# Channel product moved behind the time product: x as the stationary operand, the bias as a low-rank term beside a 64-row pass

## The chip, the cores and the metric

The kernel runs on one core of one Trainium2 chip. The metric is the device time of one execution in microseconds (us), from the first to the last instruction of the program. In the text a "pair" is two batch elements of 64 channels each, which fill the 128 partitions; a "group" is four pairs. TensorE is written PE, VectorE DVE, ScalarE ACT, GpSimd POOL and SyncE SP.

## The reference

```python
x = x + L0(x)   # einsum('bct,bcd->bdt', x, W0[subject_b]) + bias[subject_b][:, None]
x = x + L1(x)   # x @ W_base.T + scaling[e] * ((x @ Wt.T) @ A[e].T) @ B_w[e].T @ Wp.T
x = x + L2(x)   # einsum('bct,bcd->bdt', x, W2[condition_b])
x = x + L3(x)   # x @ W.T + scalings[a] * (x @ A3[a].T) @ Bm[a].T
```

x is 128 batch elements of 64 channels by 512 time steps, in fp32. L0 and L2 mix the 64 channels of one element, with a matrix chosen by its subject (8) and its condition (of 200). L1 and L3 mix the 512 time steps, with a matrix common to all and a low-rank part chosen by one of 4 and one of 8 adapters, each of rank 16. So for each element the whole is: a channel matrix L, a bias column beta, a common time matrix N13 = (I + W_base.T)(I + W.T), and a low-rank time part U R, picked by the two adapters.

## The kernel before, in words

A preamble computes from the weights what all elements share: N13 (512x512) split into a high and a low part in the fp32r format, a table of the rows R of all 32 adapter combinations (stored to DRAM, to be gathered from there), a table of the columns U, the table of the subjects' matrices, and the gathered matrices of the conditions.

Then 16 groups of four pairs follow. For each group the channel matrices of the four pairs are made on PE (`channel_products`) and brought out of PSUM by DVE (`evacuate_l`), and beta with them (`bias_times_w2` on POOL, `beta_product` on PE). For pair t:

- `y_product` (L361): four fp32 matmuls of 128 columns with x as the stationary operand and the pair's channel matrix moving. It gives the channel product transposed, time on the partitions.
- DVE adds beta out of PSUM (`y_plus_beta`, L701), ACT rounds it to the high part (L511) and DVE subtracts for the low part (`y_lo`, L559).
- PE: four matmuls of 256 columns with U stationary (L402, tile z_ps), then twelve of 512 columns with y stationary and N13 moving (L413).
- The z chain makes from z_ps the stationary operand of the low-rank pass: ACT copies the halves crosswise (zx, L531 and L532), DVE adds (zw, L758), POOL adds (zs, L842) and masks (zm, L844), ACT rounds (z_hi, L544), DVE subtracts (z_lo, L559).
- PE: two matmuls of 512 columns with R moving, z_hi (L426) and z_lo (L427) stationary. ACT copies the output out (L516) and SP stores it.

Each engine runs its own list, in the order in which it is written, and waits on semaphores; the middle twelve groups are a hardware loop on each engine. Two lookups go through registers: ACT reads the subjects of a pair two groups ahead (`load_subjects`, L448), DVE the adapter combinations (`load_combos`, L711), both by value_load from SBUF at the head of a pair's work. On ACT the work for pair t in the loop is: register loads, zx, copy of the output before, y high, z_hi, the pair's two subject matrices (`pair_w0`, L454). After z_hi these two copies and the register loads of the next pair follow, and then the wait for z_ps. POOL also gathers R by an indirect DMA (L815) for a pair one group ahead, and copies the index column for it (L811).

## Time and profile before

| | |
|---|---|
| median of 3 runs | 383.39 us (383.2 to 383.55) |
| profiled execution | span 383.3 us from the first to the last instruction, which is its own time |
| PE busy | 353.8 us (92%) |
| DVE busy | 270.9 us (71%) |
| ACT busy | 184.8 us (48%) |
| POOL busy | 163.6 us (43%) |
| granted TensorE clock | 2.4 GHz over the whole stage of the groups |

Read it so: the preamble lasts until about 56 us, where the first pair's z matmuls begin; the 64 pairs take the rest, and PE is nearly always busy there. How close the other engines are to setting the pace cannot be read from their busy shares, since much of their work stands in chains of short steps with waits.

### The profile page before, as it was taken

To read this page: it belongs to the slowest core of one execution; us is meant where nothing else is said; L and a number is where in the kernel's file an instruction comes from. 1 tells how busy PE (TensorE), PEld (TensorE's weight loads), DVE (VectorE), ACT (ScalarE), POOL (GpSimd) and SP (SyncE) were. 2 spreads that over 40 slices of the span, in tenths; PEclk is the share of its full clock that TensorE was granted. 3 is DMA by queue.
4 is the path that set the end of the run, shared out by engine and by line. 5 is a ranking of instruction groups with operands and counts; after the bars stand their busy time and mean duration, and the time that the engine had idled before them with its cause. 6 is when DMAs were issued, how large, how long until landed. Compare 5 with 4: busy or idle time off the path is not lost.

```text
span 383.3 us, 7678 instructions
## 1 busy us (share of the span) xinstructions
PE 353.8 (92%) x1918; PEld 292.3 (76%) x1918; DVE 270.9 (71%) x571; ACT 184.8 (48%) x502; POOL 163.6 (43%) x284
## 2 busy tenths in 40 slices
PE   7699399899999999999999999999999999999995
PEld 6466257787878787878787887878787878788883
DVE  2583578777777878777777777777778787777541
ACT  1032734655545455545363656554454555454442
POOL 1110604445454645444546454454546454444410
PEclk9899799999999999999999999999999999999999
DMA  5998981382838373645547373727372746364311
GB/s 168 312 326 278 331 273 56 114 245 83 248 110 229 106 217 135 202 126 187 168 135 221 96 236 108 244 82 246 109 246 86 213 139 211 117 198 132 118 69 62
DMA packets 46881, 66.94 MB, mean 175 GB/s; under 512 B 22024, under 2 KB 22672, under 8 KB 46608
## 3 DMA queue, kind: packets, MB, share of 16 engines
q1 hardware_dynamic: 39920, 47.46, 39.7%
q0 software_dynamic: 5264, 18.88, 15.2%
q10 hardware_dynamic: 1680, 0.40, 0.5%
q8 instruction: 7, 0.11, 0.1%
q14 instruction: 10, 0.08, 0.1%
HBM read 45.23 MB, written 21.50 MB: 174 GB/s over the span
## 4 chain that ended last, share of the span: by engine, by line
PE 66%; DVE 14%; ACT 6%; issue 5%; DMA 3%; ACTq 3%; DVEq 1%; SPq 0%; POOLq 0%; POOL 0%
PE bank L413 34%; PE bank L361 11%; PE bank L402 9%; DVE y_sb L559 8%; PE bank L426 3%; DMA n_sb<-w3t 3%; PE bank L427 3%; DVE y_f L701 3%; ACTq L448 3%; ACT y_sb L511 2%; ACT zx L532 2%; PE bank L330 1%; PE bank L310 1%; PE bank L342 1%; ACT z_hi L544 1%
## 5 line engine op out<-in xcount | busy, mean ns | idle before, releaser
L413 PE MATMUL bank<-n,y_sb 128*128 128x512 f32 x768 | 188.9, 395 | 0.0
L413 PEld LDWEIGHTS bank<-n,y_sb 128*128 128x128 f32 x768 | 140.3, 188 | 28.1
L842 POOL TENSOR_TENSOR zs<-zw 128x128 f32<-128x128 f32 x64 | 29.5, 460 | 159.1 <-DVE zw L758 159.1
L531 ACT COPY zx<-bank 64x256 f32<-64x256 f32 x64 | 23.7, 370 | 132.8 <-PE bank L402 132.8
L758 DVE TENSOR_TENSOR zw<-bank,zx 128x256 f32<-128x256 f32 x64 | 27.2, 425 | 64.7 <-ACT zx L532 64.4
L815 POOL DMA_INDIRECT r_sb<-r_table,r_at x64 | 65.0, 1016 | 11.4 <-issue 2.8
L559 DVE TENSOR_TENSOR y_sb<-y_f,y_sb 128x512 fp32r<-128x512 f32 x64 | 65.3, 1021 | 0.0
L402 PEld LDWEIGHTS bank<-y_sb,u_sb 128*128 128x128 f32 x256 | 37.8, 188 | 24.0 <-issue 16.3
L402 PE MATMUL bank<-y_sb,u_sb 128*128 128x256 f32 x256 | 42.4, 287 | 13.2 <-DVE y_sb L559 13.1
L511 ACT CAST y_sb<-y_f 128x512 fp32r<-128x512 f32 x64 | 39.8, 621 | 20.7 <-DVE y_f L701 20.7
L717 DVE CAST u_sb<-u_table 128x256 fp32r x128 | 48.3, 420 | 0.0
L701 DVE TENSOR_TENSOR y_f<-bank,beta_sb 128x512 f32<-128x512 f32 x64 | 43.5, 680 | 1.5 <-PE bank L361 1.5
L516 ACT COPY late<-bank 128x512 f32<-128x512 f32 x64 | 37.5, 586 | 2.7 <-PE bank L427 1.1
L361 PEld LDWEIGHTS bank<-l_sb,x_sb 128*128 128x128 f32 x256 | 33.0, 191 | 2.5 <-issue 1.0
L361 PEld LDWEIGHTS bank<-l_sb,late 128*128 128x128 f32 x256 | 33.0, 191 | 1.9
L361 PE MATMUL bank<-l_sb,late 128*128 128x128 f32 x256 | 33.7, 275 | 0.0
L361 PE MATMUL bank<-l_sb,x_sb 128*128 128x128 f32 x256 | 33.7, 275 | 0.0
L844 POOL TENSOR_TENSOR zm<-zs,own_half 128x128 f32<-128x128 f32 x64 | 30.8, 482 | 5.0
L454 ACT CAST w_b<-w_table 128x64 fp32r x128 | 24.7, 240 | 13.3 <-issue 13.3
L426 PE MATMUL bank<-r_sb,z_hi 128*128 128x512 f32 x64 | 30.6, 477 | 0.5 <-DVE z_lo L559 0.5
L559 DVE TENSOR_TENSOR z_lo<-zm,z_hi 128x128 fp32r<-128x128 f32 x64 | 18.7, 293 | 15.7 <-ACT z_hi L544 15.7
L689 DVE TENSOR_REDUCE l_sb<-bank 64x128 f32<-64x256 f32 x64 | 26.7, 417 | 1.4 <-PE bank L342 1.0
(88 smaller groups left out, 330.2 us busy)
## 6 DMA issues: line engine op xcount, KB each, us to landing
out<-late SPq DMA_DIRECT2D x64, 256.0 KB, 2.0
x_sb<-x SPq DMA_DIRECT2D x8, 1024.0 KB
late<-x SPq DMA_DIRECT2D x8, 1024.0 KB
w_f<-w_batch SPq DMA_DIRECT2D x32, 128.0 KB, 6.5
r_table<-u_table SPq DMA_DIRECT2D x2, 1024.0 KB, 6.2
w_batch<-late SPq DMA_DIRECT2D x1, 1792.0 KB, 11.8
wpt_sb<-wpt SPq DMA_DIRECT2D x2, 512.0 KB, 6.0
n_sb<-w3t SPq DMA_DIRECT2D x1, 1024.0 KB, 11.7
```

The source lines that it names most:

```text
L361: last = nc.tensor.matmul(yt_ps[j % 2][:, cols(k)], x_sb[parity][:, j, cols(k)], l_sb[parity][:, j, :], start=True, stop=True)
L402: last = nc.tensor.matmul(z_ps[even][:, 0:256], u_sb[even][:, k, :, :, :].rearrange("p h b r -> p (h b r)"), y_sb[even][:, k, :, :].rearra ...
L413: nc.tensor.matmul(out_ps[even][:, :], y_sb[even][:, k, yp, :], n13[:, k, np_, :], start=(k == 0 and yp == 0 and np_ == 0), stop=False)
L426: nc.tensor.matmul(out_ps[even][:, :], z_hi[even][:, :], r_sb[parity * GP + j][:, :], start=False, stop=False)
L511: nc.scalar.copy(y_sb[even][:, :, 0, :], y_f[even][:, :, :]).then_inc(y_hi_ready, 1)
L516: nc.scalar.copy(out_sb[slot], out_ps[even][:, :]).then_inc(out_copied, 1)
L559: return nc.vector.tensor_tensor(out_lo, value, hi.bitcast(f32), ALU.subtract)
L701: nc.vector.tensor_tensor(y_f[j % 2][:, :, :], yt_ps[j % 2][:, :].rearrange("p (k n) -> p k n", k=KT), beta_sb[parity][:, j:j + 1, :].to_b ...
L717: nc.vector.tensor_copy(u_sb[even][:, :, :, b, :], u_table[:, bass.ds(combos[b], 1), :, :, :].rearrange("p o k h r -> p (o k) h r")).then_ ...
L815: nc.gpsimd.indirect_dma_start(r_sb[parity * GP + j][:, :].bitcast(f32), None, r_table_rows, bass.IndirectOffsetOnAxis(ap=r_at[j][:, 0:1], ...
L842: nc.gpsimd.tensor_tensor(zs[even][:, :], zw[even][:, 0:128], zw[even][:, 128:256], ALU.add).then_inc(zs_ready, 1)
L844: nc.gpsimd.tensor_tensor(zm[even][:, :], zs[even][:, :], own_half[:, :], ALU.mult).then_inc(zm_ready, 1)
```

## The change

The order of the two products is turned round. PE now multiplies x (transposed on the host, split by ACT and DVE into high and low parts `x_hl`) by N13 and by U R first, into a tile `g_ps`; ACT and DVE split the result out of PSUM (`g_high`, `g_low`) into `g_hl`, and three matmuls of 512 columns with the pair's channel matrix stationary (`l_hl`, split as well) give the output. The bias enters as a product of beta and the column sums of the time matrix: `bias_and_l_product` issues one matmul with `beta_rows` stationary and `sum_sb` moving, both in partitions 64 to 127 (6 rows of them filled for each pair, the rest zero), right behind the low R pass, whose operands now stand in partitions 0 to 63 only. Beta and the column sums are computed for all pairs in the preamble, stored to DRAM and fetched back half a group at a time. In the loop `y_product`, `y_plus_beta`, `bias_times_w2`, `bw_high`, `bw_low`, `beta_product` and `evacuate_beta` are gone. The pairs are staggered: while PE works on g of pair t, z of pair t + 1 has been issued before it, and the output product of pair t - 1 comes after it.

The core of the diff (lists of PE, ACT and DVE in the loop):

```diff
-                    for k in range(KT):
-                        last = nc.tensor.matmul(z_ps[even][:, 0:256], ... y_sb ...)
-                    last.then_inc(z_done, 1)
-                    need(pe, out_copied, t - 1)
-                    ... 12 x matmul(out_ps[even][:, :], y_sb[even][:, k, yp, :], n13[:, k, np_, :])
-                    if j < 2: y_product(h, parity, j + 2, 0)
-                    need(pe, z_ready, t + 1)
-                    nc.tensor.matmul(out_ps[even][:, :], z_hi[even][:, :], r_sb[...], start=False, stop=False)
-                    nc.tensor.matmul(out_ps[even][:, :], z_lo[even][:, :], r_sb[...],
-                                     start=False, stop=True).then_inc(out_done, 1)
+                    if j < GP - 1 or before_end(h, 1):
+                        z_product(t + 1, 1 - even, (j + 1) % GP)
+                    need(pe, g_ready, t - 1)
+                    ... 12 x matmul(g_ps[even][:, :], x_hl[j][:, k, xp, :], n13[:, k, np_, :])
+                    need(pe, z_ready, t + 1)
+                    nc.tensor.matmul(g_ps[even][:, :], z_hi[even][:, :], r_sb[parity * GP + j], ...)
+                    nc.tensor.matmul(g_ps[even][:, :], z_lo[even][:, :], r_sb[parity * GP + j][0:64, :],
+                                     start=False, stop=True).then_inc(g_done, 1)
+                    if j:
+                        bias_and_l_product(t - 1, 1 - even, j - 1, parity, h)
+            def bias_and_l_product(t, even, j, parity, h):
+                need(pe, out_copied, t - 1)
+                nc.tensor.matmul(out_ps[even][:, :], beta_rows[j // 2][bias_tile, j % 2, :],
+                                 sum_sb[j // 2][bias_tile, j % 2, :], start=True, stop=False)
+                need(pe, g_ready, t + 1)
+                for lp, gp in ((0, 0), (0, 1), (1, 0)):
+                    last = nc.tensor.matmul(out_ps[even][:, :], l_hl[parity][:, lp, j, :], g_hl[even][:, gp, :],
+                                            start=False, stop=(lp == 1))
+                last.then_inc(out_done, 1)
 ACT, for each pair
-                    need(act, z_done, t + 1); 2 x zx copy; copy_out(t - 1); [bw_high | w2_high]; y_hi(t + 1)
-                    need(act, zm_ready, t + 1); z_hi; pair_w0(subjects_of_pair, parity, j)
+                    g_high(t - 1); copy_out(t - 2); z_swap(t + 1); x_high(t + 2)
+                    pair_w0(subjects_of_pair, parity, j)
+                    if j == 2 and before_end(h, 1): l_high(h + 1, 1 - parity)
+                    if j == 3 and before_end(h, 2): w2_high(h + 2, parity)
+                    z_high(t + 1)
 DVE, for each pair
-                    zw; y_plus_beta(t + 1); gather_u; z_lo; y_lo(t + 1); [evacuate_l, evacuate_beta | bw_low, w2_low]
+                    g_low(t - 1); gather_u(t + 2); z_sum(t + 1); x_low(t + 2)
+                    [evacuate_l | l_low, w2_low]; z_low(t + 1)
```

How the lists stand in the programs is shown for ACT and DVE. On ACT, in the hardware loop, from one pair's register loads (TENSOR_LOAD) to those of the next, the program before has:

```order
L448 TENSOR_LOAD subj_i
L448 ISA x3
L448 TENSOR_LOAD subj_i
L448 ISA x2
L46 ISA
L531 COPY zx<-bank 64x256
L532 COPY zx<-bank 64x256
L46 ISA
L516 COPY late<-bank 128x512
L46 REGISTER_ALU
L511 CAST y_sb<-y_f 128x4x128
L544 CAST z_hi<-zm 128x128
```

and the program of the change:

```order
L475 TENSOR_LOAD subj_i
L475 ISA x3
L475 TENSOR_LOAD subj_i
L475 ISA x2
L34 REGISTER_ALU
L510 CAST g_hl<-bank 128x512
L515 COPY out_sb<-bank 128x512
L34 REGISTER_ALU
L501 COPY zx<-bank 64x256
L502 COPY zx<-bank 64x256
L497 CAST x_hl<-x_f 128x4x128
L480 ISA
```

The two subject copies (L480) and then z_hi (L506) close the pair there. Two casts and copies of 512 columns now stand between the register loads and zx, and z_hi is the last instruction ahead of the next register loads, where before it had zx, the output copy and y high ahead of it and the subject copies behind it.

On DVE, in the same stretch, the program before has, from the sum of z (zw) to the low part of y:

```order
L758 TENSOR_TENSOR zw<-bank,zx 128x256
L701 TENSOR_TENSOR y_f<-bank,beta_sb 128x512
L717 ISA
L717 COPY u_sb<-u_table 128x8x32
L717 ISA
L717 COPY u_sb<-u_table 128x8x32
L559 TENSOR_TENSOR z_lo<-zm,z_hi 128x128
L559 TENSOR_TENSOR y_sb<-y_f,y_sb 128x4x128
```

and the program of the change, from the low part of g to the low part of z:

```order
L596 TENSOR_TENSOR g_hl<-bank,g_hl 128x512
L742 ISA
L742 COPY u_sb<-u_table 128x8x32
L742 ISA
L742 COPY u_sb<-u_table 128x8x32
L729 TENSOR_TENSOR zw<-bank,zx 128x256
L34 REGISTER_ALU
L596 TENSOR_TENSOR x_hl<-x_f,x_hl 128x4x128
L34 REGISTER_ALU
L712 TENSOR_REDUCE l_sb<-bank 64x2x64 x2
L596 TENSOR_TENSOR z_lo<-zm,z_hi 64x128
```

The 512-column subtraction that reads two SBUF tiles (x_hl) now stands directly behind zw, where before there was the sum out of PSUM and then the copies of U.

## Rows read from the trace of the kernel before

**Rows 1.** The page: busy time of each engine, share of the span, instructions.
```profile
PE 353.8 (92%) x1918; PEld 292.3 (76%) x1918; DVE 270.9 (71%) x571; ACT 184.8 (48%) x502; POOL 163.6 (43%) x284
```

**Rows 2.** Waits, 100 to 340 us: who waited for whom, us, times, longest.
```profile
ACT zx L531 <- PE bank L402: 100.8, 47, 3.1
PE bank L402 <- DVE y_sb L559: 10.9, 12, 0.9
...
SPq L254 <- ACT late L516: 184.0, 47, 5.5
```

**Rows 3.** The chain that ended last, 200 to 222 us: start, length, piece.
```profile
202.88 0.24 PE bank L342 x2
...
213.99 0.89 PE bank L361 x8
214.88 0.23 PE bank L426
...
215.35 0.47 PE bank L402 x4
215.82 2.79 PE bank L413 x12
```

**Rows 4.** Timeline, ACT's first zx and its last: start, length, instruction, idle before.
```profile
57.20 0.37 ACT L531 COPY zx<-bank 64x256 f32<-64x256 f32 x1 [0.79 <-PE bank L402]
...
375.41 0.37 ACT L531 COPY zx<-bank 64x256 f32<-64x256 f32 x1 [1.76 <-PE bank L402]
```

**Rows 5.** Timeline, DVE and POOL around the product of bias and matrices (208 to 210 us).
```profile
208.11 2.23 DVE L559 TENSOR_TENSOR y_sb<-y_f,y_sb 128x512 fp32r<-128x512 f32 x1
208.73 1.05 POOL L805 TENSOR_TENSOR bw_f<-w_f,bias_cols 128x512 f32<-128x512 f32 x1
...
209.72 0.66 POOL L811 COPY r_at<-r_rows 128x1 int32 x1
```

**Rows 6.** The first and the last of these instructions a pair earlier (203 us).
```profile
203.03 0.68 DVE L559 TENSOR_TENSOR y_sb<-y_f,y_sb 128x512 fp32r<-128x512 f32 x1
...
203.62 0.19 POOL L811 COPY r_at<-r_rows 128x1 int32 x1
```

**Rows 7.** Timeline of PE: the record of a single matmul of 512 columns.
```profile
61.37 0.40 PE L427 MATMUL bank<-r_sb,z_lo 128*128 128x512 f32 x1
```

**Rows 8.** Timeline, one pair from zx to z_hi (205 to 208 us).
```profile
205.22 0.37 ACT L531 COPY zx<-bank 64x256 f32<-64x256 f32 x1 [2.14 <-PE bank L402]
205.60 0.36 ACT L532 COPY zx<-bank 64x256 f32<-64x256 f32 x1
...
206.00 0.43 DVE L758 TENSOR_TENSOR zw<-bank,zx 128x256 f32<-128x256 f32 x1 [1.52 <-ACT zx L532]
...
206.50 0.46 POOL L842 TENSOR_TENSOR zs<-zw 128x128 f32<-128x128 f32 x1 [2.69 <-DVE zw L758]
...
207.04 0.50 POOL L844 TENSOR_TENSOR zm<-zs,own_half 128x128 f32<-128x128 f32 x1
207.05 0.63 ACT L511 CAST y_sb<-y_f 128x512 fp32r<-128x512 f32 x1 [0.48 <-DVE y_f L701]
...
207.58 0.29 ACT L544 CAST z_hi<-zm 128x128 fp32r<-128x128 f32 x1
```

**Rows 9.** Timeline of ACT where register loads directly follow z_hi.
```profile
60.30 0.30 ACT L544 CAST z_hi<-zm 128x128 fp32r<-128x128 f32 x1
61.46 0.24 ACT L454 CAST w_b<-w_table 128x64 fp32r x1 [0.86 <-issue]
```

**Rows 10.** Timeline of ACT: copy out of PSUM, then the next instruction.
```profile
69.63 0.59 ACT L516 COPY late<-bank 128x512 f32<-128x512 f32 x1
70.12 0.62 ACT L467 CAST bw_b<-bw_f 128x512 fp32r<-128x512 f32 x1
```

**Rows 11.** Timeline of DVE: evacuation of one part of the channel matrices.
```profile
45.57 0.85 DVE L689 TENSOR_REDUCE l_sb<-bank 64x128 f32<-64x256 f32 x2
```

**Rows 12.** Timeline of ACT: the first copy of an output and the last.
```profile
63.64 0.59 ACT L516 COPY late<-bank 128x512 f32<-128x512 f32 x1
...
379.17 0.58 ACT L516 COPY late<-bank 128x512 f32<-128x512 f32 x1 [1.15 <-PE bank L427]
```

More of the change, by code:

```diff
@@ L29 @@
 RB = 2 * RK
+RANKS = (E1 + E3) * RK
 R1_ROWS, Q3_ROWS = COMBOS * RK, E3 * RK
@@ L151, in build @@
+        beta_f = sb("beta_f", [B, C])
+        beta_sb = sb("beta_sb", [B, TERMS, 2 * C], f32r)
+        x_f = [sb(f"x_f{i}", [128, KT, 128]) for i in range(GP)]
+        x_hl_all = sb("x_hl", [128, GP, KT, 2, 128], f32r)
+        x_hl = [x_hl_all[:, i, :, :, :] for i in range(GP)]
         u_sb = [sb(f"u_sb{i}", [128, KT, 2, 2, RB], f32r) for i in range(2)]
@@ L156, in build @@
         z_hi = [sb(f"z_hi{i}", [128, 128], f32r) for i in range(2)]
-        z_lo = [sb(f"z_lo{i}", [128, 128], f32r) for i in range(2)]
-        out_sb = [late[:, 1, i, :] for i in range(GP)]
+        z_lo = [sb(f"z_lo{i}", [64, 128], f32r) for i in range(2)]
+        r_at = [sb(f"r_at{i}", [128, 1], i32) for i in range(GP)]
+        r_all = sb("r_sb", [128, 2 * GP, T], f32r)
+        r_sb = [r_all[:, i, :] for i in range(2 * GP)]
+        g_all = sb("g_hl", [128, 2, 2, T], f32r)
+        g_hl = [g_all[:, i, :, :] for i in range(2)]
@@ L246, in _ @@
             store_r_table(1, r_lo_ready, r_lo, q3_lo)
-            fetch_x(0, 0)
+            for j in range(2, GP):
+                fetch_x(j, j)
             fetch_w2(1, 1)
@@ new lines, in _ @@
+            pe.wait_ge(n13_ready, 1)
+            z_product(0, 0, 0)
+            channel_products(0, 0, 1)
+            pe.wait_ge(qn_ready, 1)
+            for k in range(KT):
+                pe.wait_ge(n13_ready, k + 1)
+                for part in range(2):
+                    nc.tensor.matmul(bank[7][:, :], ones_r[:, :], n13[:, k, part, :], start=(k == 0 and part == 0), stop=False)
+            nc.tensor.matmul(bank[7][:, :], pick_e[0:64, :], qn_sb[0:64, :], start=False, stop=False)
+            pe.wait_ge(pick_a_ready, 1)
@@ L392, in group @@
+            nc.tensor.matmul(bank[7][:, :], pick_a[:, :], q3_sb, start=False, stop=True).then_inc(sum_done, 1)
             def group(h, parity):
@@ L406, in group @@
-                    last.then_inc(z_done, 1)
-                    need(pe, out_copied, t - 1)
-                    for k in range(KT):
-                        if isinstance(h, int) and t == 0:
-                            pe.wait_ge(n13_ready, k + 1)
-                        for yp, np_ in ((0, 0), (0, 1), (1, 0)):
-                            nc.tensor.matmul(out_ps[even][:, :], y_sb[even][:, k, yp, :], n13[:, k, np_, :],
-                                             start=(k == 0 and yp == 0 and np_ == 0), stop=False)
+                        for xp, np_ in ((0, 0), (0, 1), (1, 0)):
+                            nc.tensor.matmul(g_ps[even][:, :], x_hl[j][:, k, xp, :], n13[:, k, np_, :],
+                                             start=(k == 0 and xp == 0 and np_ == 0), stop=False)
@@ L426, in group @@
[L426 to L428 removed]
             every_group(nc, EN.PE, group)
+            bias_and_l_product(PAIRS - 1, 1, GP - 1, 1, GROUPS - 1)
         @block.scalar
@@ L550, in group @@
                         pair_w0(subjects_of_pair, parity, j)
+                    if j == 2 and before_end(h, 1):
+                        l_high(h + 1, 1 - parity)
+                    if j == 3 and before_end(h, 2):
+                        w2_high(h + 2, parity)
+                    if more:
+                        z_high(t + 1, 1 - even)
             every_group(nc, EN.Activation, group)
-            copy_out(PAIRS - 1, 1, GP - 1, GROUPS - 1)
+            g_high(PAIRS - 1, 1)
+            copy_out(PAIRS - 2, 0, 2, GROUPS - 1)
+            copy_out(PAIRS - 1, 1, 3, GROUPS - 1)
         @block.vector
@@ new lines, in _ @@
+            z_sum(0, 0)
+            evacuate_l(0, 1)
+            add_prod(7)
+            l_low(0, 0)
+            w2_low(1, 1)
+            z_low(0, 0)
+            dve.wait_ge(part_ready, CHUNKS)
+            nc.vector.reduce_sum(beta_f[:, :], beta_part[:, :, :], axis=AXIS_X).then_inc(part_ready, 1)
+            dve.wait_ge(part_ready, CHUNKS + 1)
+            dve.wait_ge(place_ready, 5)
+            for half, mine in ((slice(0, C), in_even[:, 0:1]), (slice(C, 2 * C), place_f[:, 2:3])):
+                for term in range(2):
+                    nc.vector.tensor_scalar(beta_sb[:, term, half], beta_f[:, :], mine, None, ALU.mult).then_inc(beta_ready, 1)
```

707 lines of the change are left out of this document (394 added, 313 removed).

## Prediction, on record before the result

> **What bounds the kernel now.** I read the page first, for the busy shares: PE is busy for 92% of the span and nobody else for more than 71% [rows 1]. Then the waits of the middle of the run, to see whether PE is held up there: it waits only once in a group, 0.9 us, for DVE's y_sb, while ACT waits 2 us in the mean of every pair for PE's z [rows 2]. Then the chain that ended last, for what a pair costs on PE: z 0.47 us, N13 2.79 (twelve at 0.23), y 0.89, each of the two R passes 0.23; two channel products 0.24, in two pairs of four [rows 3]; the beta product, 512 columns as well, I put at 0.23 once a group. That is 0.47 + 2.79 + 0.89 + 0.46 + 0.12 + 0.06 = 4.79 us. The pace is that of zx from pair 0 to pair 63, 318.2 us over 63 pairs, 5.05 us [rows 4]. So PE is the bound, plus one stall of about 1 us in each group.
>
> The stall has a cause that matters below. In one pair of each group DVE's subtraction y_sb takes 2.23 us instead of 0.68 [rows 5, 6]: a POOL instruction on SBUF tiles (L805) runs from 208.73 to 209.78, and y_sb ends 0.56 us behind it, as if it had only begun then. The next POOL copy takes 0.66 us instead of 0.19 and ends just behind y_sb. So a DVE instruction with two SBUF inputs and a POOL instruction that reads SBUF run one after the other, and each can hold up the other.
>
> **The change, part by part.**
>
> PE's own work. Out go y (0.89) and beta (0.06); in come three L products of 512 columns (0.70 by the N13 row) and the bias matmul. If this and the low R pass share the array side by side, the pair costs 0.47 + 2.79 + 0.23 + 0.23 + 0.70 + 0.12 = 4.54 us; if they run one behind the other, 4.77. No row shows two 64-row matmuls. The bounds are 0 and 0.23 us for the added one; a third case, in which changing the shape of the tiles costs a drain each way, I bound by what the record of one 512-column matmul [rows 7] is longer than its spacing, 0.40 - 0.23 = 0.17, twice: 5.1. The stall of y_sb goes with L805. By PE alone the pace would be 4.54 to 5.1 us, against 5.05.
>
> The Trainium skill, TensorEngine Tiling (Array Packing), Key Properties, says both that different tiles run in parallel and that changing the tiling mode drains the engine. By the first half of this rule a pair would take 4.54 us, by the second up to 5.1. No row of before shows either.
>
> What the other engines do. Before, ACT had 2.14 us of idle time ahead of zx in the pair shown and DVE 1.52 ahead of zw [rows 8], and the register loads lay in it. In the new list I follow one turn of ACT, from z_hi of one pair to z_hi of the next, because each step waits for the one before on one engine or another:
> - z_hi to the next engine instruction, over two register loads: 1.16 us where the same stands in the trace [rows 9]; the loop form has one or two register operations more, for which I take 1.25 (an estimate; 1.16 is the lower bound). Before, this was hidden in the wait for z_ps.
> - g high 0.49 and the output copy 0.49, by the spacing behind a copy out of PSUM [rows 10].
> - the two zx and the hop to zw: 205.22 to 206.00, 0.78.
> - zw to zs 0.50, zs to zm 0.54, zm to z_hi 0.54 [rows 8].
> Sum 4.59 us: as much as PE's pair at its best. x high and, in some pairs, one more cast of 512 columns (0.53 each, from the cast's start to z_hi's in [rows 8]) and the two subject copies (0.24 each [rows 9]) come to 1.54 and fit into the 1.58 us from zw to z_hi.
>
> To that comes the collision. x high begins on ACT when zw begins on DVE (0.38 behind the second zx) and ends 0.63 later; x low on DVE, two SBUF inputs, 512 columns, is ready at 0.65 behind zw's start. POOL's zs lasts from 0.50 to 0.96. So x low waits until 0.96 and then holds POOL's zm, due at 1.04, until 1.52 (0.56, as y_sb behind L805). zm ends at about 1.95 instead of 1.54. The turn grows to about 5.04 us. Bounds: 4.59 if zm slips in first or nothing collides, 5.15 if zm begins only when x low has ended.
>
> Once a group, in the pair with j = 2, l_high stands on ACT ahead of z_hi and waits for DVE's evacuate_l: from 1.52 two reductions, 0.85 together [rows 11], to 2.37, then the cast, 0.53: z_hi at 2.93 instead of 2.0, 0.9 more. In the pair with j = 3, DVE has l_low and w2_low ahead of z_lo (1.2 us), which fits before the next g_low, since that waits for g_high 1.8 us behind z_hi. So a group takes 4 x 5.04 + 0.9 = 21.1 us, 5.27 a pair; with the slower loads I take 5.3. This exceeds PE's 4.54 to 4.77, and PE will stand idle for 0.5 to 0.8 us in each pair. The bias matmul's cost is then hidden in that idle time, in all but the drain case at its worst, which still gives 5.1.
>
> The dependence is closed: every step is behind the one before it, and being ahead on PE doesn't help. The two-pair stagger gives slack between z and R once, not in every turn.
>
> DMAs: x comes in 64 loads of 256 KB in place of 16 of 1 MB, plus four small ones a group for the bias and sums; SP waits for the output copies 184 us in 47 pairs [rows 2], 3.9 in each, and that idle time hides their issue; without it each issue would delay an output store.
>
> The preamble. It loses little: the beta and sum products add eight matmuls of 512 columns and two in fp32 (some 3.7 us by N13 rows and the fp32 ones at four times 0.23) on PE between the first z and the first g, while ACT has the same eight subject pairs with register loads in front of x high. I put the first z where it is now (ACT's first zx at 57.2 [rows 4]). But the first output comes later: before, its copy is at 63.6 [rows 12]; now the sums (4), two turns of ACT in which g(0) and g(1) are made, and L(0) with its hops (1.5) lie between z(0) and it: 57 + 4 + 2 x 5.3 + 1.5 = 73.
>
> The sum: first copy 73; 61 turns at 5.3, 323.3; the last two pairs, with no loads behind them, about 1; from the last copy's start to the end 4.1 as now (383.3 - 379.17). 401.4 us against the profiled 383.3, which equals the median 383.4 within 0.03%. The forecast is 401.
>
> **The rivals.**
> - *No collision* (it ends on the other side). If x low doesn't hold zm, the turn is 4.59, a group 4 x 4.59 + 1.1 = 19.5 (evacuate_l then ends at 2.1, z_hi at 2.7 instead of 1.58), 4.87 a pair: 73 + 297 + 5 = 375 us. It speaks against it that the rows show the collision in both directions [rows 5]. It decides from a turn below about 5.0. The page SBUF — State Buffer of the Trainium skill, Who interferes with whom, speaks for the collision: a DVE instruction with two SBUF inputs contends with a GpSimd one that reads SBUF, and whoever issued first holds the pair to the end. 10%.
> - *Register loads cost ACT nothing* (they are read ahead while ACT waits for zm): the turn falls to 3.8, PE is the bound at 4.54 or 4.77 a pair: 71 + 61 x 4.54 + 5 = 353 to 367 us. Against it: where loads follow z_hi in the trace, ACT is idle for 0.86 us [rows 9]. 12%.
> - *DVE becomes late too*: if z_lo, its two register loads and g_low do not fit behind z_hi in the pairs with evacuate_l and l_low, up to 1.5 us a group comes on top, 5.65 a pair: 73 + 345 + 5 = 423 us. DVE's work for a pair adds up to about 3.6 us and it loads registers while it computes; so 12%.
> - *The 64-row pair does not overlap, or drains*: under my forecast it changes nothing; if the loads cost nothing it moves that rival from 353 to 367 or, with drains, 387. It is in that rival's share.
>
> **How the numbers follow.** Forecast 64%, DVE late 12%, loads free 12%, no collision 10%, and 2% for a time that can't be told from before. What a measurement of this kernel can tell from no change is about 0.2%. Within the forecast the turn may be 5.15 to 5.4 and the preamble 4 us off either way, 389 to 411. The range that leaves out no more than two in ten goes from 370 (no collision, and the loads-free case only at its slow end) to 413 (part of DVE late). Slower: 64 + 12 = 76%; same 2%; faster 22%.
>
> **What would show it.** In the changed profile: PE busy below 90% in the middle with a wait for z_lo or g_lo of 0.5 us or more in nearly every pair; ACT idle by "issue" ahead of g_hl once a pair, about 0.9 us; zm on POOL at about 0.9 us instead of 0.50 and x_hl's subtraction at about 1.0 instead of 0.68; the pace 5.3 us. If zm stands at 0.46 to 0.50, the collision is wrong; if ACT waits for PE ahead of g_hl, the loop through ACT isn't the bound, and PE is.

## The result, and the profile after

| | before | after |
|---|---|---|
| median | 383.29 us (382.61 to 383.55, 4 runs) | 413.21 us (412.16 to 413.67, 4 runs) |
| ratio after / before, 95% interval | | 1.078 [1.076, 1.080] |
| profiled span | 383.3 us | 411.5 us |
| first copy of an output / last | 63.64 / 379.17 us [rows 12] | 78.41 / 408.38 us |
| zx to zx, pair 0 to pair 63 | 5.05 us [rows 4] | 5.35 us |

The change made the kernel 7.8% slower. The forecast was 401 us with a range up to 413: the direction and the chain that was forecast are there, and the time lies 0.2 us above the range, since two terms of the sum were too small and a third, the step from the profiled span to the time, was put at nothing.

The page of after, busy times (as [rows 1]) and the chain that ended last, by engine and by line ("q" is the engine's sequencer: register work and branches):

```profile
PE 376.9 (92%) x1670; PEld 270.7 (66%) x1670; DVE 254.5 (62%) x580; ACT 223.5 (54%) x568; POOL 181.4 (44%) x279
...
issue 19%; ACT 17%; DVE 16%; POOL 14%; ACTq 14%; PE 9%; DMA 5%; DVEq 5%; POOLq 0%
```

PE's busy share is 92% as before, of a longer span and with 248 matmuls fewer, so the share of the whole run alone tells nothing. The chain does: PE has 9% of it, and ACT, DVE, POOL, their sequencers and "issue" nearly all the rest. The waits of after from 120 to 360 us (as [rows 2]) give the places:

```profile
DVE g_hl L596 <- ACT g_hl L510: 57.0, 45, 1.7
ACT g_hl L510 <- issue: 41.8, 45, 1.5
ACT z_hi L506 <- POOL zm L921: 33.5, 33, 1.1
...
ACT l_hl L520 <- DVE l_sb L712: 16.3, 11, 1.5
...
PE bank L324 <- DVE x_hl L596: 7.5, 11, 0.9
...
PE bank L385 <- DVE l_sb L712: 6.7, 12, 0.6
```

ACT waits by "issue" ahead of g_hl in each of 45 pairs, 0.93 us in the mean: the two register loads. It waits for zm, 1.0 us in 33 pairs, where before it waited for PE's z; in this window it never waits for PE. PE waits in two places of a group only: ahead of channel products, for the channel matrices (L385), and ahead of z, for x low (L324).

A turn in which ACT has no once-a-group work, which the text below calls the plain turn, on ACT:

```profile
203.28 0.37 ACT L501 COPY zx<-bank 64x256 f32<-64x256 f32 x1
...
205.92 0.30 ACT L506 CAST z_hi<-zm 128x128 fp32r<-128x128 f32 x1 [0.96 <-POOL zm L921]
207.25 0.59 ACT L510 CAST g_hl<-bank 128x512 fp32r<-128x512 f32 x1 [1.03 <-issue]
```

The next zx is at 208.36: 5.08 us. The turn that starts there is one in a pair with j = 2; it is shown on all engines:

```profile
208.36 0.37 ACT L501 COPY zx<-bank 64x256 f32<-64x256 f32 x1
...
209.14 0.42 DVE L729 TENSOR_TENSOR zw<-bank,zx 128x256 f32<-128x256 f32 x1 [0.17 <-ACT zx L502]
...
209.71 0.46 POOL L919 TENSOR_TENSOR zs<-zw 128x128 f32<-128x128 f32 x1 [2.45 <-DVE zw L729]
209.78 0.93 DVE L596 TENSOR_TENSOR x_hl<-x_f,x_hl 128x512 fp32r<-128x512 f32 x1 [0.22 <-ACT x_hl L497]
...
210.24 0.79 POOL L921 TENSOR_TENSOR zm<-zs,own_half 128x128 f32<-128x128 f32 x1
...
210.64 0.85 DVE L712 TENSOR_REDUCE l_sb<-bank 64x128 f32<-64x256 f32 x2
...
211.52 0.62 ACT L520 CAST l_hl<-l_sb 128x512 fp32r<-128x512 f32 x1 [1.48 <-DVE l_sb L712]
...
212.05 0.29 ACT L506 CAST z_hi<-zm 128x128 fp32r<-128x128 f32 x1
...
212.78 0.59 ACT L510 CAST g_hl<-bank 128x512 fp32r<-128x512 f32 x1 [0.44 <-issue]
...
213.88 0.37 ACT L501 COPY zx<-bank 64x256 f32<-64x256 f32 x1
```

Read it from zx to zx, 5.52 us. x_hl on DVE takes 0.93 (0.87 in the plain turn) beside zs, where the subtraction of the same size in [rows 6] takes 0.68, and zm 0.79 instead of the 0.50 of [rows 8]: the collision. Then l_hl waits 1.48 us for the second reduction, and z_hi stands behind it: it comes 3.69 us behind zx, where in the plain turn it comes 2.64 behind. But from z_hi to g_hl it is only 0.73 us, against 1.33, so the turn is no more than 0.46 us longer than the plain 5.06. The turns of the loop, from zx to zx, are 5.0 to 5.1 twice in every group, 5.52 in the pair with j = 2, and 5.78 or 6.18 us in the pair with j = 3; mean over 40 pairs 5.40. That j = 3 pair, which begins with the zx at 213.88:

```profile
213.82 0.69 DVE L596 TENSOR_TENSOR g_hl<-bank,g_hl 128x512 fp32r<-128x512 f32 x1 [1.17 <-ACT g_hl L510]
...
214.83 0.42 DVE L729 TENSOR_TENSOR zw<-bank,zx 128x256 f32<-128x256 f32 x1
215.30 0.69 DVE L596 TENSOR_TENSOR x_hl<-x_f,x_hl 128x512 fp32r<-128x512 f32 x1
215.39 0.92 POOL L919 TENSOR_TENSOR zs<-zw 128x128 f32<-128x128 f32 x1 [3.00 <-DVE zw L729]
...
215.91 0.95 DVE L596 TENSOR_TENSOR l_hl<-l_sb,l_hl 128x512 fp32r<-128x512 f32 x1
216.39 0.79 POOL L921 TENSOR_TENSOR zm<-zs,own_half 128x128 f32<-128x128 f32 x1
...
216.78 0.95 DVE L596 TENSOR_TENSOR w_b<-w_f,w_b 128x512 fp32r<-128x512 f32 x1
...
217.22 0.30 ACT L506 CAST z_hi<-zm 128x128 fp32r<-128x128 f32 x1 [1.14 <-POOL zm L921]
```

DVE comes late into this turn. Its g_low begins at 213.82, 0.45 us behind the end of ACT's cast (212.78 + 0.59), because z_low of the turn before was late and DVE's own two register loads stand between; so zw begins 0.95 us behind zx instead of 0.78, and x_hl only 0.47 behind zw instead of 0.64. Now x_hl is ahead of zs. Three subtractions with two SBUF inputs each (x low, l_low, w2_low) and POOL's two steps take turns: x_hl holds zs, zs holds l_hl, l_hl holds zm, zm holds w_b. z_hi comes 1.83 us behind zs's start, where in [rows 8] it is 1.08.

PE where it doesn't wait, from one z to the next:

```profile
82.03 0.64 PE L324 MATMUL bank<-x_hl,u_sb 128*128 128x256 f32 x4
...
85.31 0.40 PE L449 MATMUL bank<-r_sb,z_hi 128*128 128x512 f32 x1
85.64 0.49 PE L450 MATMUL bank<-r_sb,z_lo 64*128 64x512 f32 x1
85.64 0.50 PE L401 MATMUL bank<-sum_sb,beta_rows 64*128 64x512 f32 x1
86.07 0.97 PE L407 MATMUL bank<-g_hl,l_hl 128*128 128x512 f32 x3
86.88 0.29 PE L324 MATMUL bank<-x_hl,u_sb 128*128 128x256 f32 x1
```

The two 64-row matmuls do start together, but z to z is 4.85 us, not 4.42 (4.54 without the channel products' 0.12). From high R to low R it is 0.33 instead of 0.23; the two side by side take 0.43 before the next matmul starts, where the forecast's first case had 0.23; the three L products take 0.81 instead of 0.70. Two matmuls in 128 rows, one behind the other, would be 0.46, so the overlap itself saves next to nothing. The six matmuls take 1.57 us; six at 0.23 would be 1.38.

And the preamble, DVE's list:

```profile
26.61 1.39 DVE L675 TENSOR_TENSOR l_sb<-l_sb,ident 64x512 f32<-64x512 f32 x2 [7.76 <-DMA l_sb<-w0t]
...
28.75 1.89 DVE L683 TENSOR_TENSOR u_table<-bank,out_sb 128x512 f32<-128x512 f32 x3
```

DVE waits 7.76 us for the subjects' matrices w0, and the sums from which R is made (L683, and a copy ahead of them) stand behind that wait. ACT's first zx is at 61.18 us, 4.0 later than before.

### The profile page after: what moved, and what is told of

The parts are those of the page before. It is cut to its first block, busy times and chain, and to the rows that moved or that the text cites. A ratio compares the mean times of both kernels' runs of the same rounds, so it can differ in the third digit from the quotient of the medians.

```text
span 411.5 us, 7738 instructions
## 1 busy us (share of the span) xinstructions
PE 376.9 (92%) x1670; PEld 270.7 (66%) x1670; DVE 254.5 (62%) x580; ACT 223.5 (54%) x568; POOL 181.4 (44%) x279
## 4 chain that ended last, share of the span: by engine, by line
issue 19%; ACT 17%; DVE 16%; POOL 14%; ACTq 14%; PE 9%; DMA 5%; DVEq 5%; POOLq 0%
ACTq L475 11%; POOL zm L921 8%; POOL zs L919 6%; DMA l_sb<-w0t 5%; DVE zw L729 4%; ACT out_sb L515 4%; DVEq L736 4%; PE bank L445 4%; ACT zx L502 4%; DVE l_sb L712 3%; ACT zx L501 3%; ACT x_hl L497 2%; ACT z_hi L506 2%; DVE u_sb L742 2%; DVE beta_part L748 1%
## 5 line engine op out<-in xcount | busy, mean ns | idle before, releaser
L445 PE MATMUL bank<-n,x_hl 128*128 128x512 f32 x768 | 189.7, 395 | 0.0
L445 PEld LDWEIGHTS bank<-n,x_hl 128*128 128x128 f32 x768 | 139.7, 188 | 29.6
L596 DVE TENSOR_TENSOR g_hl<-bank,g_hl 128x512 fp32r<-128x512 f32 x64 | 44.3, 692 | 79.8 <-ACT g_hl L510 78.4
L510 ACT CAST g_hl<-bank 128x512 fp32r<-128x512 f32 x64 | 37.5, 586 | 52.6 <-issue 49.0
L407 PE MATMUL bank<-g_hl,l_hl 128*128 128x512 f32 x192 | 62.0, 431 | 0.1
L596 DVE TENSOR_TENSOR x_hl<-x_f,x_hl 128x512 fp32r<-128x512 f32 x64 | 52.1, 814 | 9.5 <-ACT x_hl L497 8.8
L324 PE MATMUL bank<-x_hl,u_sb 128*128 128x256 f32 x256 | 43.2, 291 | 12.2 <-DVE x_hl L596 12.1
L506 ACT CAST z_hi<-zm 128x128 fp32r<-128x128 f32 x64 | 19.0, 297 | 56.2 <-POOL zm L921 56.2
L324 PEld LDWEIGHTS bank<-x_hl,u_sb 128*128 128x128 f32 x256 | 37.1, 190 | 18.4 <-issue 15.1
L497 ACT CAST x_hl<-x_f 128x512 fp32r<-128x512 f32 x64 | 39.7, 620 | 1.5
L515 ACT COPY out_sb<-bank 128x512 f32<-128x512 f32 x64 | 37.9, 592 | 1.8 <-PE bank L407 1.8
L480 ACT CAST w_b<-w_table 128x64 fp32r x128 | 24.7, 240 | 11.3 <-issue 11.3
```

The source lines that it names most:

```text
L324: last = nc.tensor.matmul(dst, lhs(k), rhs(k), start=(k == 0), stop=(k == KT - 1), **flags)
L407: last = nc.tensor.matmul(out_ps[even][:, :], l_hl[parity][:, lp, j, :], g_hl[even][:, gp, :], start=False, stop=(lp == 1))
L445: nc.tensor.matmul(g_ps[even][:, :], x_hl[j][:, k, xp, :], n13[:, k, np_, :], start=(k == 0 and xp == 0 and np_ == 0), stop=False)
L497: nc.scalar.copy(x_hl[j][:, :, 0, :], x_f[j][:, :, :]).then_inc(x_hi_ready, 1)
L515: nc.scalar.copy(out_sb[slot], out_ps[even][:, :]).then_inc(out_copied, 1)
L596: return nc.vector.tensor_tensor(out_lo, value, hi.bitcast(f32), ALU.subtract)
```

## The experiments

All are edits of the changed kernel; times are medians, ratios are against the kernel before on the same chip (382.9 to 383.6 us). "Turn" is zx to zx. The diffs are shortened: words stand in them for longer stretches of code.

**e1: the w0 wait behind R's sums (preamble, DVE).**

```diff
-            dve.wait_ge(loaded["w0"], 32); w0_f += ident (two adds)
             dve.wait_ge(qn_done, 1); qn_sb copy; r_f adds
+            dve.wait_ge(loaded["w0"], 32); w0_f += ident (two adds)
```

> Edit: on DVE in the preamble the wait for the subjects' matrices (w0, landed at 26.6 us in the changed kernel) and the two additions behind it go back behind qn and the four r_f, as in the kernel before. Theory P (this wait made the preamble of the change late: r_f at 28.8 us against 21.3 before): the first output copy comes 4 to 7 us earlier than 78.4, the time falls from 413 to 406 to 409. Rival Q (the preamble is late for another reason, ACT's register loads or DVE's chain ahead of x_hl): within 1.5 us of 413.

409.80 us, ratio 1.069 [1.067, 1.072]: 3.4 us less, just short of the theory's 406 to 409; the first output copy comes 3.65 us earlier, at 74.76. The adds are at 26.67, where the changed kernel has them at 26.61, with an idle time of 0.51 us instead of 7.76, R's sums run at 22 to 26 us, and the first zx is at 57.60 instead of 61.18. The rival, no change, is out. So the late start is this wait, and the forecast's "where it is now" (57.2) was what the other order would have given.

**e2: ACT's register loads behind x high.**

```diff
-                        subjects_of_pair = load_subjects(h + 2, j)     # head of the pair
                     ... g_high; copy_out; z_swap; x_high
+                        subjects_of_pair = load_subjects(h + 2, j)
                         pair_w0(subjects_of_pair, parity, j)
```

> Edit: in the loop ACT's two register loads of a pair stand behind the cast x_high instead of at the head of the pair, so that they run while ACT waits for POOL's mask. Theory A (the closed turn z_hi, ACT's register loads, g_hl, output copy, zx, zw, zs, zm, z_hi sets the pace of 5.40 us): the turn loses about 1.1 us and falls below PE's own 4.97 us a pair, the pace becomes 4.95 to 5.1 and the time 390 to 397. Theory B (PE's own list is the bound, the idle time of ACT costs nothing): 413, unchanged.

390.21 us, 1.019 [1.017, 1.021]: 23.0 us less from moving two register loads a pair, the largest single effect. Turn 4.98 over the run. ACT now has its idle time ahead of z_hi (58.0 us in 36 pairs, waiting for zm); and PE, from z to z, goes at 4.84, 4.85 + 0.24 and 4.86 + 0.23 us:

```profile
240.29 0.64 PE L324 MATMUL bank<-x_hl,u_sb 128*128 128x256 f32 x4
245.13 0.63 PE L324 MATMUL bank<-x_hl,u_sb 128*128 128x256 f32 x4
249.98 0.40 PE L385 MATMUL bank<-w_b 128*128 128x256 f32 x2
250.22 0.65 PE L324 MATMUL bank<-x_hl,u_sb 128*128 128x256 f32 x4
255.08 0.40 PE L385 MATMUL bank<-w_b 128*128 128x256 f32 x2
255.31 0.64 PE L324 MATMUL bank<-x_hl,u_sb 128*128 128x256 f32 x4
```

That is PE's own list without a wait, 4.96 in the mean of four pairs. With ACT's loads out of the turn PE is the bound, at 4.96 us.

**e3: x low behind z_low on DVE.**

```diff
-                    if later: x_low(t + 2, (j + 2) % GP)      # ahead of evacuate_l, l_low, w2_low, z_low
+                    if later: x_low(t + 2, (j + 2) % GP)      # last
```

> Edit: in the loop DVE's 512-column subtraction x_low stands behind z_low instead of directly behind zw; the register loads stay. Theory A with the collision at the shared SBUF port: zs and zm on POOL go back to 0.46 to 0.50 us, the turn shortens by about 0.45 us, pace 5.0 to 5.15, time 393 to 400. Rival (the collision lengthens POOL's instructions but is hidden elsewhere): 411 to 415. If x_hl is then late for PE's z matmuls, a wait of PE for x_hl shows in every pair and the gain is less than half.

394.69 us, 1.031 [1.028, 1.034]: 18.5 us less, loads in place. zm is back at its own time:

```profile
250.51 0.46 POOL L919 TENSOR_TENSOR zs<-zw 128x128 f32<-128x128 f32 x1 [2.13 <-DVE zw L729]
251.04 0.46 POOL L921 TENSOR_TENSOR zm<-zs,own_half 128x128 f32<-128x128 f32 x1
```

ACT now waits for PE ahead of g_hl (40.3 us in 43 pairs), and PE goes from z to z in 5.06, 5.15 and 5.07 us, near its own list with a short wait for the late x low. So either term, loads or collision, taken away alone brings the chain down to about PE's list; the loss needs both.

**e4: low R pass and bias matmul over all 128 rows.**

```diff
-z_lo = [64, 128];  matmul(g_ps, z_lo, r_sb[...][0:64, :])
+z_lo = [128, 128]; matmul(g_ps, z_lo, r_sb[...])
-matmul(out_ps, beta_rows[...][bias_tile, ...], sum_sb[...][bias_tile, ...])
+matmul(out_ps, beta_rows[...][:, ...], sum_sb[...][:, ...])
```

> Edit: the low R pass and the bias matmul use all 128 rows again (z_lo over 128 partitions; the bias tiles zero outside their 6 rows), one behind the other. In the trace of the change the stretch from the high R pass to the end of the output product takes 1.57 us for 6 matmuls that would take 1.40 at 0.23 each. Theory A (the turn through ACT, DVE and POOL sets the pace): PE's row spacings go to 0.23 and PE waits longer; the time stays within 3 us of 413. Theory B (PE is the bound): 0.17 to 0.2 us less in each pair, 400 to 403.

412.66 us, 1.077 [1.073, 1.081], where the change has 1.078: no difference. PE does its list faster and waits longer for x_hl (10.5 us in 12 pairs against 7.5 in 11). The cost of the tiles' shape is hidden here.

**e5: register loads moved on both engines** (e2, and on DVE load_combos behind zw, the copies of U behind x low).

```diff
-                        combos = load_combos(t + 2)            # head of DVE's pair
                     g_low(t - 1, 1 - even)
-                        gather_u(combos, t + 2, even)
                     z_sum(t + 1, 1 - even)
+                        combos = load_combos(t + 2)
                         x_low(t + 2, (j + 2) % GP)
+                        gather_u(combos, t + 2, even)
```

> Edit: ACT's register loads behind x_high as in e2, and DVE's register loads behind zw, with the copies of U moved behind x_low. Theory A: PE-bound, pace 4.95 to 5.05, time 388 to 395, no more than 3 us better than e2 alone unless DVE's loads took ACT's place in the turn. Theory B: 413.

411.66 us, 1.075 [1.072, 1.077]. Missed: nearly all of e2's gain is gone. The loads only changed whom they delay:

```profile
DVE x_hl L595 <- issue: 39.6, 34, 1.5
...
ACT l_hl L520 <- DVE l_sb L711: 21.8, 9, 2.5
...
PEld bank L324 <- DVE u_sb L741: 15.4, 11, 1.5
```

x low waits 1.2 us in each of 34 pairs for the loads, evacuate_l is that much later, ACT's l_high waits up to 2.5 us for it, and z_hi stands behind l_high. The copies of U, moved in the same edit, are late for PE as well (L324, the last line); no run separates the two. The collision is gone in e5, zs and zm are both at 0.46 us, and the time is no better for it.

**e6 and e7: a full rearrangement, in 128 and in 64 rows.** e6 is e1, e2, e4 and this list of DVE; e7 is the same without e4.

```diff
+ g_low, z_sum, evacuate_l, load_combos, z_low, x_low, gather_u, l_low, w2_low
```

> Edit: the w0 wait back behind r_f; ACT's register loads behind x_high; on DVE zw, evacuate_l, register loads, z_low, x_low, the copies of U, l_low, w2_low, in this order; the low R pass and the bias matmul over 128 rows. If all three causes (turn, collision, tile shapes) are as told, PE alone sets the pace: 4.77 to 4.85 us a pair, first output copy at 72 to 75, time 371 to 379, below the kernel before. If DVE's register loads enter the turn as they did in e5, 385 to 395.

> Edit: as e6, but with the 64-row low R pass beside the 64-row bias matmul of the change. With PE as the bound, the switch of tile shapes shows in full: theory C (two side by side in 64 rows cost more than two in 128 rows behind one another, about 0.2 us a pair in all): 9 to 13 us slower than e6. Rival (they pay off, as half a pass is saved): faster than e6 by up to 15 us.

385.38 us, 1.007 [1.004, 1.009], and 390.62 us, 1.020 [1.017, 1.023]. Both missed: e6 was expected at 371 to 379 us and lies in its rival's 385 to 395, and e7 was expected 9 to 13 us behind e6. Turn in the loop 4.92 and 5.01. Now that PE is near the bound, the rows count, but for less than expected: 5.2 us, 0.09 us in each pair; PE's own list differs by 4.96 - 4.79 = 0.17. About half of it is hidden, in e6, behind waits of PE for the copies of U, which stand last in DVE's list (22 waits, 0.45 us in the mean).

**e8: e1, e2 and e3 together.**

> Edit: the change with three moves alone: w0 wait back behind r_f, ACT's register loads behind x_high (e2), x_low behind z_low (e3); DVE's loads and everything else as in the change. If e2 and e3 each already reach PE's own list (about 4.97 us a pair), their sum gains nothing in the loop beyond it: pace 4.92 to 4.98, time 383 to 387. If something of the turn was still left in e2 (390) and e3 (395), no less than that.

391.95 us, 1.024 [1.021, 1.027]. Missed: e2 and e1 alone would add up to 386.8, so the late x low costs 5 us here. The two cures don't add, since either one alone comes near PE's list, and x low behind everything else makes PE's next z late: z to z is 5.06 and 5.15 in the pairs in which e2 has 4.85 and 5.09. e3 has the same spacings as e8 to 0.01 us, 5.04 in the mean, with ACT's loads in place: once x low is last, the loads cost nothing more, and what e3 stands above PE's 4.96 is the late x low.

**e9: the once-a-group work last, in the changed kernel.**

```diff
+                    if more: z_high(t + 1, 1 - even)           # ACT; DVE likewise with z_low, l_low, w2_low
                     if j == 2 and before_end(h, 1): l_high(h + 1, 1 - parity)
                     if j == 3 and before_end(h, 2): w2_high(h + 2, parity)
-                    if more: z_high(t + 1, 1 - even)
```

> Edit, made to the changed kernel alone: the work that comes once a group (on ACT l_high and w2_high, on DVE l_low and w2_low) stands behind the pair's z_hi and z_lo instead of ahead of them. My theory: in the changed kernel's loop the turns of zx are 5.06 in the pairs without this work, 5.52 with l_high, and 5.8 to 6.2 with w2_high, l_low and w2_low. With this work out of the turn all are about 5.06, the step between two rounds of the loop stays (0.4 in 8 pairs): pace 5.11 instead of 5.40 in the loop, 60 x 0.29 = 17 us less, 394 to 399 us. Rival: the casts only come back elsewhere, since ACT's next g_high and DVE's next g_low stand behind them and are in the same closed turn: pace 5.3 to 5.4, 405 to 413 us. Told apart by the turns of zx in the pairs j = 2 and j = 3, and by the wait of g_hl on either engine.

407.3 us, 1.065 [1.062, 1.067]: 5.9 us less. My theory missed; the time is inside the rival's numbers. The turns in the chain are 5.52 (j = 2), 5.35 or 5.61 (j = 3) and 5.0 to 5.1, except that the turn behind the 5.61 is now 5.2 to 5.4. In the j = 3 pair:

```profile
213.56 0.30 ACT L506 CAST z_hi<-zm 128x128 fp32r<-128x128 f32 x1 [1.02 <-POOL zm L921]
213.76 0.62 ACT L487 CAST w_b<-w_f 128x512 fp32r<-128x512 f32 x1
215.10 0.59 ACT L510 CAST g_hl<-bank 128x512 fp32r<-128x512 f32 x1 [0.72 <-issue]
```

zw is in time again, zs takes 0.46 us and z_hi is no longer held, but the cast then stands ahead of the loads and g_hl, in the same closed turn. In a chain that closes over one engine's list, moving work within the list frees only what filled an idle time or made a collision: here 0.4 to 0.6 us in the j = 3 pair, nothing in the j = 2 pair.

**e10: e1, e2 and e4, DVE's list as in the change.**

> The changed kernel with three edits together: ACT's register loads behind x_high, the wait for w0 behind r_f in the preamble, the low R pass and the bias matmul over all 128 rows; DVE's list as in the change. The first two alone gave 23.0 and 3.4 us less. Theory one: with ACT's loads away the turn still goes through zm and DVE (z_hi waits 2 us for zm, g_hl on DVE waits by issue), PE is not the bound, and the rows give nothing: 413.2 - 23.0 - 3.4 = 386.8, between 385 and 388. Theory two: PE is the bound once the loads are away, and the 0.085 us a pair that the rows gave with the other order of DVE come on top: 380 to 383. Told apart by whether PE waits for z_lo or x_hl in the pairs, and by the time.

384.09 us, 1.0025 [1.0006, 1.0044], between the two theories. Where PE doesn't wait, its z to z is 4.67 in a pair without channel products and 4.90 with, 4.79 in the mean, but 5.3 and 5.6 in turn in the pair with j = 1:

```profile
249.22 0.85 PE L407 MATMUL bank<-g_hl,l_hl 128*128 128x512 f32 x3
250.23 0.50 PE L385 MATMUL bank<-w_b 128*128 128x256 f32 x2 [0.15 <-DVE l_sb L711]
250.56 0.67 PE L324 MATMUL bank<-x_hl,u_sb 128*128 128x256 f32 x4
```

**e11 and e13: copies of U early, once-a-group work last.** e11 is e6 with gather_u ahead of z_low, evacuate_l behind x low, l_high and w2_high behind z_high. e13 has l_high in the pair j = 3, ahead of z_high, instead.

```diff
-                    if j == 2 and before_end(h, 1): l_high(h + 1, 1 - parity)   # e11, behind z_high
+                    if j == 3 and before_end(h, 1): l_high(h + 1, 1 - parity)   # e13, ahead of z_high
```

> The combined version (385.4 us: loads behind, w0 behind, full rows, DVE's x_low behind z_low) with two more moves: on DVE the copies of U stand between the register loads and z_low, in the time in which z_low waits for z_hi, and evacuate_l and the casts that come once a group stand behind x_low; on ACT l_high and w2_high stand behind z_high. Theory: in the combined version PE waits 0.26 to 0.5 us for u_sb in about half of the pairs, pace 4.93 in the loop against 4.80 by PE's own list; u_sb is now 0.5 to 0.9 us earlier, the wait goes, and the pace is 4.80 to 4.85: 6 us less, 377 to 381 us, faster than the kernel before (383). Rival: evacuate_l now delays the next g_low and so the output products, or the copies of U hold up POOL's zs or zm: pace 4.93 or more, 385 to 392 us.

> The version with the early copies of U and the once-a-group work last (413.3 us), with one move on ACT: l_high stands in the pair j = 3, ahead of z_hi, instead of behind z_hi of j = 2, where it waited 1.9 us for evacuate_l. Theory: that wait alone made the turns of 5.6 and 6.2 us in that version; without it its other turns, 4.90 to 4.96, hold for all, and DVE no longer has its register loads between z_low and g_low, where they hold the turn of the full-rows version at 4.95. Pace 4.85 to 4.92, 376 to 381 us. Rival: evacuate_l behind x_low and the two casts at the end of DVE's list push the next g_low and x_low late in any case (PE waited 1.5 us for x_hl): pace 5.1 or more, 392 to 405 us.

413.26 us, 1.080 [1.078, 1.082], and 391.36 us, 1.020 [1.018, 1.023]. Both missed their theory, and neither lies in its rival's range (385 to 392, 392 to 405). In e11 l_high asks for an evacuation that was moved to the end of DVE's pair, with g_high, the output copy and zx queued behind it:

```profile
208.09 0.30 ACT L506 CAST z_hi<-zm 128x128 fp32r<-128x128 f32 x1 [0.26 <-POOL zm L919]
210.26 0.62 ACT L520 CAST l_hl<-l_sb 128x512 fp32r<-128x512 f32 x1 [1.86 <-DVE l_sb L711]
```

Once a group 1.9 us, and 22 us more in the whole than e13, from which e11 differs by the place of this cast alone. In e13 three turns of four are 4.80 to 4.99 and the fourth is 5.5 to 5.6, in which PE's second channel products wait for the same evacuation.

**e12 and e14: the second channel products behind the z matmuls of j = 2**, in e10 and in e13.

```diff
                         z_product(t + 1, 1 - even, (j + 1) % GP)
+                    if j == 2 and before_end(h, 1): channel_products(h + 1, 1 - parity, 1)
...
-                    if j < 2 and before_end(h, 1): channel_products(h + 1, 1 - parity, j)
+                    if j == 0 and before_end(h, 1): channel_products(h + 1, 1 - parity, 0)
```

> The version with the loads of ACT behind x_high, the w0 wait behind r_f and full rows (384.1 us, pace 4.96), and one more move on PE: the second two channel products of a group stand behind the z matmuls of the pair j = 2 instead of at the end of the pair j = 1. Theory: PE's own list of that version is 4.67 us in a pair and 4.90 in one with channel products, 4.79 in the mean; the rest of the pace, 0.17 us a pair, is the wait of the second channel products for evacuate_l, 0.3 to 0.9 us once a group (z to z on PE 5.15 to 5.6 in that pair). Behind the z matmuls the evacuation is done in time, the wait goes, and 61 x 0.15 = 9 us are saved: 374 to 378 us, faster than the kernel before (383). Rival: PE's wait only moves, to R's wait for z_lo, since the turn over ACT and DVE is as long in these pairs because l_high waits for evacuate_l on ACT: 381 to 385 us.

> The version with l_high in j = 3 (391.4 us), and on PE the second two channel products of a group behind the z matmuls of the pair j = 2. Theory: in that version three turns of four are 4.80 to 4.99, and only one is 5.5 to 5.6, where PE's second channel products wait for evacuate_l (z to z on PE 5.55). Behind the z matmuls, 0.5 us later, they wait no more and that turn falls to 4.9: mean 4.87, pace over all 4.89, 391.4 - 61 x 0.18 = 380 us, 378 to 382: faster than the kernel before (383.5) by 0.9%. Rival: the wait moves, since l_high or x_low of that pair are as late as the evacuation, as when the same move gave nothing in the version with the loads at the head of DVE's list: 388 to 392 us.

e12: 383.65 us, 1.0004 [0.9993, 1.0014], the rival's range: PE's wait for the matrices went and the time didn't. The turns stayed at 5.26, 4.98, 4.70, 5.14 in one group and 5.02, 4.74, 4.70, 5.14 in the next, mean 4.96 as in e10, so they are set outside PE. On DVE, from z_low to the next g_low:

```profile
246.02 0.29 DVE L597 TENSOR_TENSOR z_lo<-zm,z_hi 128x128 fp32r<-128x128 f32 x1 [1.22 <-ACT z_hi L508]
247.47 0.69 DVE L597 TENSOR_TENSOR g_hl<-bank,g_hl 128x512 fp32r<-128x512 f32 x1 [1.15 <-ACT g_hl L512]
```

g_low begins 1.45 us behind z_low, and 1.0 us behind the end of the cast on ACT that it needs (245.89 to 246.47); between the two stand DVE's register loads. That they hold this turn is my reading of these rows; no run takes them away without putting them in another turn.

e14: 384.33 us, 1.004 [1.002, 1.005], between its two theories. The wait did go (turns 4.81 to 5.05, mean 4.91): 7 us less than e13, not 11. The long turn fell from 5.5 or 5.6 to 4.8 or 4.9, but the one behind it came up from 4.80 to 5.04.

**Where the best version stands.** Output copies of e12, the first and the last:

```profile
73.63 0.59 ACT L517 COPY out_sb<-bank 128x512 f32<-128x512 f32 x1
...
378.51 0.58 ACT L517 COPY out_sb<-bank 128x512 f32<-128x512 f32 x1 [0.86 <-PE bank L407]
```

They are 304.9 us apart, before 315.5 [rows 12]: 10.6 us less. The first comes at 73.63 instead of 63.64, 10.0 us later, and nearly all of that is the stagger: ACT's first zx is at 57.50, only 0.3 us behind the 57.20 of before. These are spans of one execution each. e12's is 381.7 us, 1.6 us shorter than the 383.3 profiled before, though the medians are equal; the next section says why. None of the fourteen versions is faster than the kernel before.

## Why the prediction missed by size, point by point

- *What bounds before, and that a closed turn over ACT, DVE and POOL would replace PE as the bound*: right. e2 and e3 each take away one of its two named terms and get 23.0 and 18.5 us back.
- *Register loads 1.25 us ahead of g_hl*: right in the mean, not in each turn. z_hi to g_hl is 1.33 us in the plain turn (1.03 of it idle), 1.34 or 1.74 in the pair with j = 3 and 0.73 in the pair with j = 2; the idle time is 0.93 in the mean, where [rows 9] has 0.86.
- *The collision, x low about 1.0, zm about 0.9*: right in kind, the records are 0.87 to 0.93 and 0.79, so it cost less than forecast: from zm's start to z_hi 0.82 us instead of 0.96.
- *The plain turn, forecast at 5.04, measured 5.06*: partly luck. The forecast's own terms add up to 5.01. The collision was 0.14 too high; the loads were 0.08 too low, and from the output copy to zx it is 0.62 us, where the sum had 0.49.
- *j = 2, 0.9 us for l_high's wait*: z_hi is in fact 1.05 us later behind zx than in the plain turn, but the turn grew by 0.46 only, since the idle time over the register loads behind it fell from 1.03 to 0.44. The sum had taken the loads as the same in every turn. This term was 0.4 us a group too high, and that hid part of the next miss.
- *j = 3, costed at nothing: "which fits before the next g_low"*: this step failed. The turn is 5.78 or 6.18 us where 5.04 was forecast. By the rows of the 5.78 one, 0.46 of the 0.72 above the plain turn is zs, which x_hl holds, and 0.17 is the late zw, both because DVE comes late out of the j = 2 pair. I had costed DVE's free time only, and not that a late DVE puts x low ahead of zs, nor that l_low then holds zm (w2_low holds neither; it is held itself). e9 takes 0.4 to 0.6 us off this turn, with the late z_low and the extra subtractions out of the way at once; it doesn't split the two. A further 0.4 us comes in every eighth turn, as idle time over the register loads (1.44 instead of 1.05); it has the period of the hardware loop's body, and what it is no run tells apart.
- *The loop together*: 5.40 us a pair where I had 5.3. From the first output copy to the last it is 330.0 us instead of 324.3: 5.7 us.
- *"I put the first z where it is now"*: this step failed, by 4.2 us (61.18 for 57), for which e1 shows the cause. The diff moved DVE's wait for w0 ahead of R's sums, and I had looked at PE's and ACT's part of the preamble only. From there to the first output copy it was 17.2 us instead of 16.0. Together 5.4 us.
- *The end*: 3.1 us from the last copy instead of 4.1. The sum by its terms: 401.4 + 5.4 + 5.7 - 1.0 = 411.5, the profiled span.
- *Span for time, "equals the median 383.4 within 0.03%"*: this step failed, by 1.7 us. The median is 413.2 and the profiled span 411.5. In every execution of the kernel before that was timed beside the experiments the span is 1.8 to 1.9 us below the time as well (381.4 against 383.26 in one of them), so the span of 383.3 from which the forecast was built seems to be that of an execution some 2 us longer than the median one (an estimate from these differences), and its agreement with the median was luck.
- *PE's own pair, 4.54 or 4.77 or 5.1*: none of the three. It is 4.96 (e2): the two 64-row matmuls start together but take 0.43 us, and each change between 128 and 64 rows costs about 0.1 us. In this kernel it is hidden (e4); in e6 against e7 it is worth 5.2 us.
- *The sign on PE, "busy below 90% in the middle with a wait for z_lo or g_lo of 0.5 us or more in nearly every pair"*: missed. From 120 to 360 us PE is busy for 226.4 of 240 us, 94% (before 96%). It never waits for z_lo, and its waits, 0.6 us in the mean, come once a group ahead of z for x low and once for the channel matrices; in the other pairs it goes from z to z in its own 4.85. The idle time is there, 5.40 - 4.96 = 0.44 us a pair instead of 0.5 to 0.8, but the two pairs of stagger gather it in two places.
- *The rivals*: with the collision gone the forecast was 375 us, with the loads free 353 to 367. e3 and e2 are the nearest to these two cases, and gave 394.7 and 390.2: in both PE's 4.96 becomes about the bound, and 57 had to be 61. So the lower end of the range stood on a PE pair that was too cheap. "DVE late too" (423) came in kind: behind j = 2, z_low, two register loads and g_low did not fit, and g_low was 0.45 us late; the price was a part of the 1.5 us a group.
- *Range*: 413.0 against 413.2. Inside the forecast, the turn of 5.4 and a preamble 4 us late were both allowed for, at 411. Both came out at or beyond that end, and nothing was left for the 1.7 us between span and time.

The Trainium skill, TensorEngine Tiling (Array Packing), Key Properties, says that different tiles run in parallel and that a change of tiling mode drains the engine. The trace agrees with the first in the starts, 85.64 twice, though the two take 0.43 us where two behind one another take 0.46. The second fits the 0.33 for 0.23 ahead of them and the 0.81 for 0.70 behind them; no row names a drain.

The Trainium skill's SBUF — State Buffer, Who interferes with whom, says that a DVE instruction with two SBUF inputs contends with a GpSimd instruction that reads SBUF. The trace agrees, x_hl 0.93 and zm 0.79, and e3, with zm at 0.46, shows what it costs here.

## What to carry to other kernels

When two engines' lists are coupled in both directions within one iteration, add up the closed turn, register loads included, and put the slow steps where an engine has idle time: two register loads on ACT cost 23 us of 413 in one place of the list and nothing that can be seen in another. Cost the work that comes once in several iterations in the turn in which it stands and in the one behind it, and against every engine that it can hold up. Ask of each wait that the diff moves, in the preamble too, what is queued behind it. A cheaper loop doesn't pay when the pipeline needs that much longer to fill: here 10.6 us gained between the first output and the last, 10.0 lost ahead of them. And compare like with like: a profiled span is not yet a time.

## What the runs showed of the hardware

- Two 64-row matmuls of 512 columns in different halves of the array started at the same time and took 0.43 us together, with 0.1 us lost ahead and 0.1 behind; in 128 rows, one behind the other, the two take 0.46. Side by side they saved nothing here: 4.85 us a pair against 4.67 (e10).
- The exclusion of DVE and POOL goes on in a row: zs 0.92, l_hl 0.95, zm 0.79, w_b 0.95, against 0.46, 0.68, 0.46 and 0.68 alone (e5).
- Two register loads on ACT or DVE leave the engine idle by 0.4 to 1.5 us where the next instruction is due right behind them (0.93 us a pair on ACT in the changed kernel, 1.2 on DVE in e5). On ACT it is 0.44 where z_hi ahead of them follows the cast l_hl without a wait, and 1.03 where z_hi itself waited for POOL.
